# Weighted expert results added to the residual rows in DRAM, instead of gathered at the end

**Profiler page.** The page is one execution under the profiler, slowest core; times in us unless marked ns, Lnnn a source line. Parts: engine busy times, 40 slices in busy tenths (PEclk is TensorE's granted clock), DMA queues, the critical chain, the costliest instruction groups (busy, mean ns, idle before and its releaser), DMA issues.

```text
span 2374.7 us, 43804 instructions; the slowest of 8 cores (2352.9 to 2374.7 us)
## 1 busy us (share of the span) xinstructions
PE 2092.8 (88%) x15292; PEld 1282.0 (54%) x15292; DVE 793.7 (33%) x1715; ACT 882.8 (37%) x1342; POOL 468.9 (20%) x513
## 2 busy tenths in 40 slices
PE   6899999999999989847999999999999999999800
PEld 3333434343333234445777777777777777777600
DVE  3434343534344355552222222222222222222133
ACT  0477776777677876301111111111111111111134
POOL 2111121212121100003312223122231222321031
PEclk9999999999999999858999999999999999999955
DMA  9466756576543533261187493874938849397187
GB/s 153 63 84 81 97 69 89 74 92 81 83 83 67 133 122 112 92 236 23 37 173 169 82 214 84 171 172 84 215 81 168 174 87 216 77 181 157 40 288 257
DMA packets 70624, 294.61 MB, mean 124 GB/s; under 512 B 31952, under 2 KB 32464, under 8 KB 55952
## 3 DMA queue, kind: packets, MB, share of 16 engines
q0 software_dynamic: 50832, 215.50, 51.0%
q1 hardware_dynamic: 19584, 76.30, 8.9%
HBM read 883.76 MB, written 91.75 MB: 411 GB/s over the span
## 4 chain that ended last, share of the span: by engine, by line
PE 81%; DVE 6%; issue 4%; DMA 4%; ACT 4%; DVEq 0%; ACTq 0%; SPq 0%; POOL 0%; POOLq 0%
PE sc L572 16%; PE sc L569 15%; PE pa L584 11%; PE pa L501 9%; PE pa L423 8%; PE sc L481 6%; PE pa L433 5%; PE sc L584 5%; DMA xr<-xres 3%; PE pa L468 2%; ACT pt L641 2%; PE pa L458 1%; PE pa L441 1%; PE pa L452 1%; PE pa L552 1%
## 5 line engine op out<-in xcount | busy, mean ns | idle before, releaser
L641 ACT ACTIVATE pt<-sc,bnd 128x1024 bf16<-128x1024 f32 (+1 forms) x576 | 586.1, 1065 | 197.3 <-PE sc L481 190.2
L668 ACT ACTIVATE sil<-sc 128x256 f32<-128x256 f32 (+1 forms) x506 | 177.4, 352 | 976.2 <-PE sc L572 941.2
L1013 DVE TENSOR_TENSOR hid<-sil,sc 128x256 bf16<-128x256 f32 (+1 forms) x506 | 191.3, 380 | 870.0 <-ACT sil L668 746.8
L572 PE MATMUL sc<-xt,gd 128*128 128x256 bf16 (+1 forms) x4048 | 461.6, 257 | 4.5 <-issue 4.5
L569 PE MATMUL sc<-xt,gd 128*128 128x256 bf16 (+1 forms) x4048 | 460.3, 257 | 1.9 <-issue 1.8
L569 PEld LDWEIGHTS sc<-xt,gd 128*128 128x128 bf16 x4048 | 356.9, 98 | 136.7 <-issue 5.2
L572 PEld LDWEIGHTS sc<-xt,gd 128*128 128x128 bf16 x4048 | 351.4, 98 | 38.4 <-issue 6.1
L501 PE MATMUL pa<-pt,vv 128*128 128x512 bf16 (+3 forms) x1280 | 341.2, 357 | 18.7 <-DVE pt L812 16.4
L584 PE MATMUL pa<-gd,hid 128*128 128x512 bf16 x1210 | 344.4, 380 | 0.0
L1122 POOL DMA_INDIRECT gd<-wgd,wdix x184 | 182.0, 989 | 607.6 <-PE pa L584 583.9
L481 PE MATMUL sc<-qT,kT 64*128 64x512 bf16 (+3 forms) x1280 | 222.0, 359 | 28.1 <-ACT pt L641 23.0
(11 more groups left out here) (193 smaller groups left out, 1200.6 us busy)
## 6 DMA issues: line engine op xcount, KB each, us to landing
wgdb<-wgd POOLq DMA_DIRECT2D x64, 768.0 KB, 9.3
ys<-ev SPq DMA_DIRECT2D x39, 512.0 KB
gd<-wgdb SPq DMA_DIRECT2D x11, 1536.0 KB, 16.2
xsb<-xw POOLq DMA_DIRECT2D x8, 1024.0 KB, 37.4
xot<-xo SPq DMA_DIRECT2D x16, 512.0 KB, 3.8
xres<-xh SPq DMA_DIRECT2D x16, 512.0 KB, 2.6
xr<-xres SPq DMA_DIRECT2D x16, 512.0 KB, 9.0
out<-outsb SPq DMA_DIRECT2D x16, 512.0 KB, 6.6
```

The lines of the kernel that those rows point to most:

```text
L572: m = e.matmul(o[:, 256:256 + n], gu[hc // 2][:, w0 + D + dc * 128:w0 + D + (dc + 1) * 128], x[:, dc * n:(dc + 1) * n], start=(dc == 0), s ...
L641: e.activation(pt[n % 3].rearrange("p (h q) -> p h q", h=2)[:, :, 0:w], sc[n % 2].rearrange("p (h q) -> p h q", h=2)[:, :, 0:w], AF.Exp, s ...
L668: e.activation(sil[g % NSIL][:, 0:nn], pb[g % 3][:, 0:nn], AF.Silu).then_inc(a_sil, 1)
L1013: e.tensor_mul(hid[g % NHID][:, 0:n], sil[g % NSIL][:, 0:n], pb[g % 3][:, 256:256 + n]).then_inc(v_hid, 1)
```

**Old kernel.**

| | us |
|---|---|
| median of 3 runs | 2372.64 |
| runs | 2368.78 to 2617.83 |
| profiled execution, its own time | 2376.34 |
| span of its slowest core (core 1) | 2374.7 |
| PE busy | 2092.8 (88%) |
| DVE busy | 793.7 (33%) |
| ACT busy | 882.8 (37%) |
| POOL busy | 468.9 (20%) |

**Reference program.**

```python
# x: (4, 4096, 1024), float32
x = layernorm(x + attention(x))                  # 16 heads of 64, causal
normed = rmsnorm(x, norm_weight)
probs = softmax(normed @ router_weight.T)        # 8 experts
topk_w, topk_idx = top_k(probs, 2)
topk_w = topk_w / sum(topk_w)
for e in range(8):                               # hidden size 2816
    hidden = silu(normed @ gate[e].T) * (normed @ up[e].T)
    moe_out += combine[..., e, None] * (hidden @ down[e].T)
x = layernorm(x + clip(alpha, -0.5, 2.0) * moe_out)
```

**Patch.** VectorE multiplies each slot's result by its factor as it moves it from PSUM. GpSimd then adds the 128 rows of a block to the residual rows of their tokens in DRAM, by an indirect transfer with an addition. The transfers of one tile run together, since a token occurs once in an expert; those of a tile wait until those of the tile before have landed. Empty slots add to 128 spare rows behind the residual rows. The factors go to a table in DRAM (`wtab`), from which one indirect transfer for each block reads 128 of them. The additions of a tile are issued two tiles later in GpSimd's program, after its first weight piece, and those of the last two tiles at its end. The last stage loads the summed rows into eight buffers (three before), sums them on VectorE, computes the variance on ScalarE as before, and normalises on VectorE instead of ScalarE.

```diff
+    xres = nc.dram_tensor("xres", [TOK + 128, D], F32, kind="Internal").ap()
+    wtab = nc.dram_tensor("wtab", [2 * TOK, 1], F32, kind="Internal").ap()
...
-    ys = nc.dram_tensor("ys", [SLOTS, D], F32, kind="Internal").ap()
...
+    zb = [place_at(f"zb{i}", [128, D], F32, oG + 4096 * i) for i in range(NZ)]
+    outsb = [place_at(f"outsb{i}", [128, D], F32, oG + 4096 * (NZ + i)) for i in range(NO)]
+    sqd = place_at("sqd", [128, D], F32, oG + 4096 * (NZ + NO))
...
         for tt in range(NT):
+            k = tt % NZ
             e.wait_ge(v_mean, tt + 1)
             if tt >= 1:
                 e.wait_ge(a_var, tt)
-            e.activation(sqd[:, :], zb[tt % 3][:, :], AF.Square, bias=rs[0][:, 2 * (tt % 3):2 * (tt % 3) + 1],
-                         accum_out=rs[1][:, tt % 3:tt % 3 + 1]).then_inc(a_var, 1)
+            e.activation(sqd[:, :], zb[k][:, :], AF.Square, bias=rs[0][:, 2 * k:2 * k + 1],
+                         accum_out=rs[1][:, k:k + 1]).then_inc(a_var, 1)
             e.wait_ge(a_var, tt + 1)
             n += 1
-            e.activation(rs[2][:, tt % 3:tt % 3 + 1], rs[1][:, tt % 3:tt % 3 + 1], AF.Ln, scale=1.0 / D,
+            e.activation(rs[2][:, k:k + 1], rs[1][:, k:k + 1], AF.Ln, scale=1.0 / D,
                          bias=smalls[:, 3:4]).then_inc(a_lnv, 1)
             e.wait_ge(a_lnv, n)
-            e.activation(rs[3][:, tt % 3:tt % 3 + 1], rs[2][:, tt % 3:tt % 3 + 1], AF.Exp, scale=-0.5).then_inc(a_rstd, 1)
-            e.wait_ge(v_rstd, tt + 1)
-            if tt >= 2:
-                e.wait_ge(l_out[tt % 2], 16 * (tt // 2))
-            e.activation(outsb[tt % 2][:, :], zb[tt % 3][:, :], AF.Identity, scale=rs[3][:, tt % 3:tt % 3 + 1],
-                         bias=rs[4][:, tt % 3:tt % 3 + 1]).then_inc(a_out, 1)
...
+        def output_tables():
+
+            step(e.tensor_scalar(tmp, first, 0.0, cs[:, C_OUT:C_OUT + 1], ALU.is_equal, ALU.mult))
+            step(e.scalar_tensor_tensor(six[:, :], tok, -1.0, tmp, ALU.add, ALU.add))
+            step(e.scalar_tensor_tensor(tmp, first, 32.0, pair, ALU.mult, ALU.add))
+            e.tensor_scalar(wix[:, :], tmp, -32.0, 0.0, ALU.add, ALU.max).then_inc(v_oix, 1)
...
             for tq in range(n // 128):
                 r = ROWS0[t] + tq
                 for half in range(2):
-                    if half == 0 and r >= NEV:
-                        e.wait_ge(l_ys[r % NEV], 16 * (r // NEV))
-                    e.tensor_copy(ev[r % NEV][:, half * 512:half * 512 + 512], pb[3 + 2 * tq + half][:, :]).then_inc(v_ev, 1)
-
-        def shift(tt):
-            k = tt % 3
+                    if half == 0:
+                        e.wait_ge(l_w[r % NW], 16 * (r // NW + 1))
+                        if r >= NEV:
+                            e.wait_ge(l_add[(r - NEV) % 4], 16 * ((r - NEV) // 4 + 1))
+                    e.tensor_scalar(ev[r % NEV][:, half * 512:half * 512 + 512], pb[3 + 2 * tq + half][:, :],
+                                    wsl[:, base // 128 + tq:base // 128 + tq + 1], None, ALU.mult).then_inc(v_ev, 1)
+
+        def centred(tt):
+            k = tt % NZ
             e.wait_ge(a_rstd, 2 * NT + tt + 1)
-            e.tensor_tensor(rs[4][:, k:k + 1], rs[0][:, 2 * k:2 * k + 1], rs[3][:, k:k + 1], ALU.mult).then_inc(v_rstd, 1)
+            if tt >= NO:
+                e.wait_ge(l_out[tt % NO], 16 * (tt // NO))
+            e.tensor_scalar(outsb[tt % NO][:, :], zb[k][:, :], rs[0][:, 2 * k:2 * k + 1], rs[3][:, k:k + 1],
+                            ALU.add, ALU.mult).then_inc(v_out, 1)
 
         for tt in range(NT):
-            k = tt % 3
-            e.wait_ge(l_xr[k], 16 * (tt // 3 + 1))
-            e.wait_ge(l_y1[k], 16 * (tt // 3 + 1))
-            if tt >= 3:
-                e.wait_ge(a_out, tt - 2)
-            step(e.scalar_tensor_tensor(zb[k][:, :], y1[k][:, :], cw1[:, tt:tt + 1], xr[k][:, :], ALU.mult, ALU.add))
-            e.wait_ge(l_y2[k], 16 * (tt // 3 + 1))
-            step(e.scalar_tensor_tensor(zb[k][:, :], y2[k][:, :], cw2[:, tt:tt + 1], zb[k][:, :], ALU.mult, ALU.add,
-                                        accum_out=rs[5][:, k:k + 1]))
-            e.engine_nop().then_inc(v_z, 1)
+            k = tt % NZ
+            e.wait_ge(l_z[k], 16 * (tt // NZ + 1))
+            step(e.tensor_reduce(rs[5][:, k:k + 1], zb[k][:, :], axis=AX.X, op=ALU.add))
             e.tensor_scalar(rs[0][:, 2 * k:2 * k + 1], rs[5][:, k:k + 1], -1.0 / D, None, ALU.mult).then_inc(v_mean, 1)
             if tt >= 1:
-                shift(tt - 1)
-        shift(NT - 1)
+                centred(tt - 1)
+        centred(NT - 1)
...
+        def load_factors(t):
+            base, n = TILES[t]
+            for tq in range(n // 128):
+                r, blkno = ROWS0[t] + tq, base // 128 + tq
+                if r >= NW:
+                    e.wait_ge(v_ev, 2 * (r - NW + 1))
+                e.indirect_dma_start(out=wsl[:, blkno:blkno + 1], out_offset=None, in_=wtab,
+                                     in_offset=bass.IndirectOffsetOnAxis(ap=wix[:, blkno:blkno + 1], axis=0)).then_inc(l_w[r % NW], 16)
+
+        def add_rows(t, tq):
+            r, blkno = ROWS0[t] + tq, TILES[t][0] // 128 + tq
+            if tq == 0:
+                for q in range(ROWS0[max(t - 1, 0)], ROWS0[t]):
+                    e.wait_ge(l_add[q % 4], 16 * (q // 4 + 1))
+            e.wait_ge(v_ev, 2 * (r + 1))
+            e.indirect_dma_start(out=xres, out_offset=bass.IndirectOffsetOnAxis(ap=six[:, blkno:blkno + 1], axis=0),
+                                 in_=ev[r % NEV][:, :], in_offset=None, compute_op=ALU.add).then_inc(l_add[r % 4], 16)
...
+                if k == 0 and t >= 2:
+                    for tq in range(TILES[t - 2][1] // 128):
+                        add_rows(t - 2, tq)
+            if t == 0:
+                e.wait_ge(l_wtab, 16)
+                e.wait_ge(v_oix, 1)
+            load_factors(t)
+            if t == 1:
+                e.wait_ge(l_xres, 16 * NT)
+                e.wait_ge(l_trash, 16)
+        for t in (NTL - 2, NTL - 1):
+            for tq in range(TILES[t][1] // 128):
+                add_rows(t, tq)
...
-        for i, (base, n) in enumerate(TILES):
-            for tq in range(n // 128):
-                r = ROWS0[i] + tq
-                e.wait_ge(v_ev, 2 * (r + 1))
-                e.dma_start(out=ys[base + tq * 128:base + (tq + 1) * 128, :], in_=ev[r % NEV][:, :]).then_inc(l_ys[r % NEV], 16)
-
-
-        e.wait_ge(p_u, HC * len(TILES))
-        for tt in range(NT + 2):
-            if tt < NT:
-                if tt >= 3:
-                    e.wait_ge(v_z, tt - 2)
-                e.dma_start(out=xr[tt % 3][:, :], in_=xres[tt * 128:(tt + 1) * 128, :]).then_inc(l_xr[tt % 3], 16)
-            if tt >= 2:
-                o = tt - 2
-                e.wait_ge(a_out, o + 1)
-                e.dma_start(out=out[o * 128:(o + 1) * 128, :], in_=outsb[o % 2][:, :]).then_inc(l_out[o % 2], 16)
-        e.wait_ge(l_out[0], 16 * 8)
-        e.wait_ge(l_out[1], 16 * 8)
+        e.wait_ge(v_cw, 1)
+        e.dma_start(out=wtab.rearrange("(p q) o -> p (q o)", p=128), in_=cw[:, :]).then_inc(l_wtab, 16)
+
+        def load_z(tt):
+            e.dma_start(out=zb[tt % NZ][:, :], in_=xres[tt * 128:(tt + 1) * 128, :]).then_inc(l_z[tt % NZ], 16)
+
+        for i in range(4):
+            e.wait_ge(l_add[i], 16 * len(range(i, ROWS0[NTL], 4)))
+        for tt in range(NZ):
+            load_z(tt)
+        for tt in range(NT):
+            e.wait_ge(v_out, tt + 1)
+            e.dma_start(out=out[tt * 128:(tt + 1) * 128, :], in_=outsb[tt % NO][:, :]).then_inc(l_out[tt % NO], 16)
+            if tt + NZ < NT:
+                load_z(tt + NZ)
+        for i in range(NO):
+            e.wait_ge(l_out[i], 16 * (NT // NO))
```

More of the change, by code:

```diff
@@ L144 @@
 NEV = 3
+NZ = 8
+NO = 4
+NW = 8
 NHID = 5
@@ L166 @@
 MAGIC = 1.5 * 2.0 ** 23
-C_IOTA, C_TU, C_TH, C_HC, C_ID2, C_A, C_B, C_C, C_J, C_KEY, C_P1, C_TT, C_I128 = 0, 8, 24, 32, 54, 56, 79, 102, 125, 148, 156, 157, 189
-NCST = 317
+C_IOTA, C_TU, C_TH, C_HC, C_ID2, C_A, C_B, C_C, C_J, C_KEY, C_P1, C_TT, C_I128, C_OUT = 0, 8, 24, 32, 54, 56, 79, 102, 125, 148, 156, 157, 189, 317
+NCST = 318
 def build_nc():
@@ L189, in build_nc @@
     tri = nc.dram_tensor("tri", [128, 256], F32, kind="ExternalInput").ap()
-    xres = nc.dram_tensor("xres", [TOK, D], F32, kind="Internal").ap()
+    xres = nc.dram_tensor("xres", [TOK + 128, D], F32, kind="Internal").ap()
+    wtab = nc.dram_tensor("wtab", [2 * TOK, 1], F32, kind="Internal").ap()
     xn = nc.dram_tensor("xn", [TOK, D], BF16, kind="Internal").ap()
     wgdb = nc.dram_tensor("wgdb", [(E * NSTG + len(REST)) * 128, 6 * D], BF16, kind="Internal").ap()
-    ys = nc.dram_tensor("ys", [SLOTS, D], F32, kind="Internal").ap()
     out = nc.dram_tensor("out", [TOK, D], F32, kind="ExternalOutput").ap()
@@ L215, in build_nc @@
     rs = [place(f"rs{i}", [128, 64], F32) for i in range(12)]
-    pos1 = place("pos1", [128, NT], I32)
-    pos2 = place("pos2", [128, NT], I32)
```

(60 more changed lines are left out.)

**Forecast.** TensorE and weight loads were taken to bound the expert tiles, DMA the tail. 2248.5 + 7 + 4 + 48 + 3 gave about 2310.5 us, 64 less; 2372.6 - 64 + 5 gave about 2314 us, range 2300 to 2350 us.

**Outcome.** New time over old: 0.985, so faster.

The changed kernel is 1.5% faster: the ratio of its time to the time before is 0.985, with a 95% interval of 0.9808 to 0.9892. That is about 2337 us, 35 us less; its median over five runs, 2371.07 us (2335.69 to 2550.62, against 2373.65 us before), contains disturbed runs, which the ratio leaves out. The 2337 us lie inside the predicted range, 2300 to 2350 us, and 23 us above the predicted 2314 us; by the ratio it is a change within 2%, the outcome that had been given 0.24, and not the one that had been given 0.66.

A forecast was written before the change was run, and what follows sets the result against it.

The forecast's parts named there:

- The last stage: After the last eviction: removing 16.8 MB of gathers ends the kernel at about 2310.5 us instead of 2374.7, 64 us less.
- the outcome that had been given 0.24: Whole kernel: a time within 2% of the time before, chance 0.24.
- the one that had been given 0.66: Whole kernel: faster by over 2%, chance 0.66.
- the two bounds that it held to be alike: After the last eviction: plain-queue transfers, at least 48.5 us, and VectorE's passes over 16 tiles, some 45 us.
- Additions cost more than plain writes: Adding transfers in the weight queue: 39 of 512 KB, each reading as well as writing, about 3 us each.
- The loss during the expert tiles: Expert tiles: one to three adds nearly fit, as weights come only some 6 us early; 5 us of stalls allowed.
- the allowance of 5 us of stalls: Expert tiles: 5 us added to the forecast for adds of about 3 us each ahead of weights.
- The rival in the prediction: Adds of 12 us a block stall eight expert changes 8 to 15 us, the tail 15; about 2425 us; slower by over 2%: 0.10.

**Why the prediction was right in its direction and large term, and wrong in its sum.**

The prediction said 2314 us, 59 us less than before, and the kernel takes about 2337 us, 35 us less. It lies in the stated range because the range was wide enough for a loss that the prediction had not seen; the gain by over 2%, held the most likely, did not come.

**The last stage: right.** The forecast was that taking the 16.8 MB of gathers out of the end would save 64 us. Measured on core 1, from the last tile's eviction to the end, it was 128.7 us and is 65.6 us: 63.1 us. Its terms, from the last eviction's end: 7 us were estimated for the last additions to land, and it was some 9.4 us (2274.4 to 2283.8); 4 us for the first rows, which took 3.8 us; 51 us for the sixteen tiles, which took 49.6 us. Of the two bounds that it held to be alike, only the transfers' was met: their queue was 80.1% busy over 61 us, 49 us, while VectorE's two passes and small steps took 2.2 us a tile at the end of the stage, and not 2.8 us. The 10.36 us that it read for a load of residual rows was the longest on the old chain; the others took 4.9 to 10.0 us. With three and two buffers instead of eight and four that stage took 80.0 us, so some 47 us came without the deeper buffers and 16 us with them.

**Additions cost more than plain writes: right, and it mattered little.** The last pair of additions landed 8.21 us after its issue, and the same pair as plain writes in 3.94 us. The Trainium skill, in Collectives: The Full Stack (The bandwidth ceiling: the fold count and why AG ≠ RS ≠ AR), says of its reducing collectives that they are slower than copying ones because the add reads two sources, and not because the sum takes time. If that holds for an addition to DRAM, it takes about twice a write, and the ratio of 2.1 measured here is near that; no run here shows that the second read is the reason. Inside the expert tiles the difference bought nothing: with plain writes the short tiles took 247.1 to 261.9 us in all, no less than with additions.

**The loss during the expert tiles: wrong, both in size and in kind.** The step that failed is the allowance of 5 us of stalls, argued from weights that came some 6 us early and would be delayed by the additions' bytes. That mechanism exists: TensorE waited 3.9 us for weights on core 1, where it had not before, with additions that moved nothing the full tiles lost 1 us at most, and with all additions moved into the full tiles they lost 41 to 62 us and the kernel was no faster than before (ratio 1.0018). But it is the small part. What GpSimd's issues do to TensorE had no term in the prediction. The tiles before the last eviction lost 25.6 us on core 1, of which 19.8 us are in the seven tiles of 128 slots, and the bytes are not the cause there. A loss of 5 us, as allowed, would have left core 1 at about 2317 us.

**The main cause of the missing gain** is that on one die TensorE is held up in a tile of 128 slots (a short tile) while GpSimd issues transfers without a break. The change put two additions of 1.6 us each ahead of a weight piece and two row gathers, and the run of issues grew from three to seven. On the slower die each short tile of core 1 went from some 32 us to 34 to 36 us. The two runs that show it: with all row numbers out of bounds, so that the additions were issued but moved nothing, the seven short tiles still took 234.3 to 250.4 us in all, against 235.3 to 239.3 us in the changed kernel on the same chip. With the additions moving all their bytes in the same short tiles, but issued singly, they took 226.4 to 232.9 us, and 225.7 to 227.4 us with none issued (on another chip). Issued late in the tile but still in a pair, between two weight pieces, the short tiles took 232.2 to 254.7 us (also on another chip, in runs that scattered by 75 us); so the place alone does not help, and four issues in a row were enough on one core. The sharpest picture came when the second addition of a tile had to wait for the first: GpSimd then issued held-back weight pieces in one go at the start of a short tile, and TensorE worked 2.7 us out of 10 while 0.00 MB moved, with its gaps inside groups of products that wait for nothing. On the other die runs of nine issues and more cost nothing like it: there a short tile took 31.1 to 31.5 us in the changed kernel, against 30.8 to 31.1 us before.

The Trainium skill, in Perfetto Trace Analysis (What "DMA-bound" means), says that a row of the issuing engine filled with DMA slices shows the making of descriptors, and not the movement of data. The first 5 of those 10 us agree: GpSimd's row is filled for 3.92 of 5 us and no data moves.

**The clock took a share.** Where the gaps in a short tile came close together, the granted clock fell to the lower of its two levels, 1.2 GHz (mean 0.69 in the 5 us behind the gaps of one tile), and such tiles, three of the seven on core 1, took about 36 us instead of 34. That is some 5 of the 19.8 us.

**What stays open** is how GpSimd's issues reach TensorE. The profile calls the gaps "issue", time in which no semaphore was waited for. TensorE's supply of instructions would fit: a short tile starts about 71 products in 5 us and a full tile 40, full tiles showed hardly any such gaps, and the die that loses is the one whose short tiles took 32 us instead of 31 before the change as well. No run tests this by itself. In the tile with gaps from 1305 to 1318 us, with the second addition waiting for the first, the instruction queues moved nothing from 1303 to 1319 us, so those gaps did not end with a transfer of instructions. Nor is it known what makes a run harmful: its number of issues, its length, its place, or what is in it. Runs of three inside a short tile left it at about 32 us and one of seven did not, but late in the tile a run of four cost up to 5 us on one core and a run of eight under 1 us on another.

**The rival in the prediction,** additions of 12 us a block that push the kernel to 2425 us, did not come about: a pair landed in 8.2 us. But the fear behind it, that additions hold the weight queue, became true when they were moved: each change of expert then cost 4 to 11 us.

**What to carry to other kernels.**

When work moves from the end of a kernel into its busy part, count not only its bytes but also its issues on the issuing engine, and where in time they fall: 6 to 10 us of GpSimd's issues in a row cost TensorE 2 to 4 us in each tile of small products here, on one die, though GpSimd had time to spare. Spread such issues between the others, one at a time (here that gave back 8 us of the short tiles, though not yet a kernel faster beyond the intervals), and let no wait hold GpSimd back and release it into a burst. Read each die by itself, since only the slowest core counts: here one die gained some 55 us and the other, which sets the time, 35.

**What the runs showed that was not expected.**

- Skipped indirect transfers, all of whose rows are out of bounds, take GpSimd as long as real ones (0.99 us for a weight piece, 1.6 us for an addition), and in a run they slow TensorE as much as real ones.
- Before the change, too, TensorE had gaps on core 1 behind the run of three issues, 0.2 and 0.5 us at 12 and 13 us into each short tile, and on core 5 none there. They are most of the difference between the 31.8 us and the 30.9 us of their short tiles.
- The two dies differ: in every run one took some 1 us more in each short tile than the other even without additions (225.7 to 227.4 us against 218.0 us in all), and only that one lost to the issues. Which of the dies it is changed from chip to chip.
- Plain indirect writes in a run (1.0 us of GpSimd each) disturbed the short tiles no less than additions did (1.6 us each): 247.1 to 261.9 us in all seven, against 236.6 to 240.4 us with additions on the same chip.
- The multiplying eviction of 128x512 took 743 ns where the copy had taken 681 ns:

```profile
L1022 DVE COPY ev<-pa x55: 678/681/682, 1152.0 to 2247.8; 128x512 f32<-128x512 f32 x55
```

```profile
L1033 DVE TENSOR_SCALAR ev<-pa,wsl x55: 740/743/746, 1154.0 to 2273.6; 128x512 f32<-128x512 f32 x55
```
